# Packed input loads from two queues, a one-step leaky relu, and new instruction orders in a four-layer graph kernel

**Trace summary.** How to read it: one execution, slowest core, us unless ns; L and a number is a source line. 1 busy time by engine, 2 the same in 40 slices (tenths; PEclk the granted TensorE clock), 3 DMA queues, 4 the chain that set the end, 5 groups by cost and what they waited for, 6 DMA issues and landing times.

```text
span 151.4 us, 2865 instructions; the slowest of 8 cores (147.8 to 151.4 us)
## 1 busy us (share of the span) xinstructions
PE 134.8 (89%) x982; PEld 128.0 (85%) x982; DVE 109.2 (72%) x345; ACT 95.4 (63%) x204; POOL 95.1 (63%) x120
## 2 busy tenths in 40 slices
PE   7598499999629999999999989999999989999970
...
DVE  0033861879995497889986994796969975988772
ACT  3034635789782579958996465969968247464461
POOL 3033061767980239537899998989989969453441
PEclk9999659999975899999999999999999999999997
DMA  4589787946300000310000000000000000000242
...
DMA packets 12558, 9.50 MB, mean 63 GB/s; under 512 B 3712, under 2 KB 12288, under 8 KB 12544
## 3 DMA queue, kind: packets, MB, share of 16 engines
...
## 4 chain that ended last, share of the span: by engine, by line
PE 62%; issue 10%; DVE 7%; POOL 6%; ACT 5%; DMA 5%; SPq 2%; POOLq 0%; ACTq 0%; DVEq 0%
PE ps L974 28%; PE ps L981 14%; PE ps L962 8%; DMA wide<-in_xT 5%; PE ps L1251 3%; DVE wk_lo L691 3%; POOL feat L311 3%; PE ps L1261 2%; PE ps L1114 2%; SPq L242 2%; ACT bufa L430 1%; PE ps L1266 1%; PE ps L1220 1%; POOL wide L364 1%; POOL edge L311 1%
## 5 line engine op out<-in xcount | busy, mean ns | idle before, releaser
L317 POOL TENSOR_TENSOR sm<-sm,minus_half 128x2 f32<-128x2 f32 (+1 forms) x16 | 11.8, 738 | 12.0 <-DVE sm L728 11.9
L311 POOL TENSOR_TENSOR feat<-rest,feat 128x512 fp32r<-128x512 f32 x12 | 16.0, 1333 | 2.8 <-ACT feat L425 2.5
L311 POOL TENSOR_TENSOR feat<-wide,feat 128x512 fp32r<-128x512 f32 x4 | 5.1, 1282 | 18.7 <-ACT feat L425 18.7
L425 ACT ACTIVATE val<-ps 128x512 fp32r<-128x512 f32 x12 | 7.2, 597 | 6.9 <-PE ps L981 4.7
L974 PE MATMUL ps<-feat,edge 128*128 128x256 f32 x64 | 9.9, 301 | 1.7 <-DVE wk_lo L685 1.7
L731 DVE TENSOR_TENSOR val<-ps,val 128x512 fp32r<-128x512 f32 x12 | 8.2, 686 | 4.2 <-ACT val L425 4.0
L962 PE MATMUL ps<-wk_hi,feat 128*128 128x512 f32 x32 | 11.0, 403 | 0.2 <-DVE val L731 0.2
L974 PEld LDWEIGHTS ps<-feat,edge 128*128 128x128 f32 x64 | 9.1, 206 | 2.1 <-DVE wk_lo L685 2.0
L974 PE MATMUL ps<-val,edge 128*128 128x258 f32 x64 | 10.1, 305 | 0.4 <-issue 0.4
L962 PE MATMUL ps<-feat,qk_hi 128*128 128x256 f32 x32 | 7.3, 325 | 2.9 <-DVE val L731 2.9
L974 PEld LDWEIGHTS ps<-val,edge 128*128 128x128 f32 x64 | 9.0, 207 | 0.8 <-issue 0.7
...
## 6 DMA issues: line engine op xcount, KB each, us to landing
...
```

The source lines that it names most:

```text
L311: pool.tensor_tensor(lo, full, hi.bitcast(F32), ALU.subtract).then_inc(s[done], 1)
L317: pool.tensor_tensor(rstd[g][:, ts], veps[g][:, ts], minus_half[:, ts], ALU.pow).then_inc(s["rs"], 1)
L425: act.activation(hi, full, ACT.Copy).then_inc(s[done], 1)
```

**Old kernel.**

| before | |
|---|---|
| time, median of 3 runs | 153.61 us |
| the profiled execution's own time | 153.21 us |
| its span on the slowest core (0) | 151.4 us |
| spans of the 8 cores | 147.8 to 151.4 us |
| PE busy | 134.8 us (89%), 982 matmuls |
| DVE, ACT, POOL busy | 109.2, 95.4, 95.1 us |
| mean granted PE clock, core 0 | 0.948 |
| DMA | 9.50 MB in 12558 packets, 12288 of them under 2 KB and 3712 under 512 B |

**Reference program.**

```python
def L0(x, adj):                     # attention weighted by the adjacency
    q, k, v = x @ Wq.T + bq, x @ Wkey.T + bkey, x @ Wv.T + bv
    w = adj * exp(q @ k.T);  w = w / sum(w, 2)
    return w @ v
def L1(X, A):                       # leaky relu, K = 3 steps
    Xw = X @ Wv + bv;  sj = Xw @ aw[:d];  si = Xw @ aw[d:]
    e = leaky_relu(sj[:, None, :] + si[:, :, None] + ab, negative_slope=0.2)
    T = A * exp(e);  T = T / (sum(T, -1) + 1e-12)
    H = 0
    for k in range(3):
        H = H + X @ Wk[k] + bk[k];  X = T @ X
    return relu(H)
def L2(x, adj):                     # two hypergraph convolutions, hidden width 512
    h = layer_norm(relu(hconv(x, adj, W1, b1)), gamma, beta)
    return hconv(h, adj, W2, b2) + x
def L3(x, adj):
    agg = (adj @ x) / max(sum(adj, -1), 1e-6)
    return relu(concat([x, agg], 2) @ W.T)
for layer in (L0, L1, L2, L3):
    x = layernorm(x + layer(x, adj))
```

**Change tried.** The host lays every input out as it will stand in SBUF (partition, then all of its elements in a row), so each load is one plain copy. The bias of the query weights is a column of `Wqb`; nine small vectors are one array `cols`; the value and hop weights of the second layer are two loads. Three loads are issued from ScalarE's queue. `zs` becomes one Prelu with slope 0.2, `lk` is gone, `e1` is one Exp over both tiles. Waits on weights are split or moved to the array that is needed. The four orders are rewritten; the beginnings of the lists are shown below.

```diff
 PE_ORDER
-    warm_up:0 fold_score:0 fold_biases:0 v:01 t:0 v:2 t:1 sT:0 v:3 t:2 sT:1 pv:0 sT:2 t:3 gram:0 pv:1 gram:1 drow:0
-    fold_layer1:0 x1T:0 sT:3 pv:2 drow:1 y2:0 gram:2 siT:0 x1T:1 pv:3 y2:1 y10:0 siT:1 drow:2 sum_layer2:0 x1T:2
+    warm_up:0 fold_score:0 fold_biases:0 v:01 t:0 v:2 sT:0 t:1 v:3 t:2 sT:1 pv:0 t:3 gram:0 fold_layer1:0 pv:1
+    drow:0 sT:2 gram:1 x1T:0 sT:3 drow:1 y2:0 pv:2 siT:0 x1T:1 pv:3 gram:2 y2:1 y10:0 siT:1 drow:2 sum_layer2:0
...
 ACT_ORDER
-    xT_hi:0 value_hi:0 xT_hi:1 score_hi:0 v_hi:0 HTb:0 v_hi:1 xT_hi:2 t_hi:01 xT_hi:3 v_hi:2 eT:0 v_hi:3 pT_hi:0
-    t_hi:2 eT:1 HTb:1 layer1_hi:0 pT_hi:1 t_hi:3 G_hi:0 HTb:2 eT:2 G_hi:1 pT_hi:2 drow:0 x1:0 layer2_w1_hi:0
+    value_hi:0 xT_hi:01 score_hi:0 v_hi:0 xT_hi:2 HTb:0 t_hi:0 xT_hi:3 v_hi:12 eT:0 layer1_hi:0 t_hi:1 v_hi:3
+    pT_hi:0 t_hi:2 eT:1 HTb:1 t_hi:3 pT_hi:1 G_hi:0 HTb:2 drow:0 x1:0 adj_sum:0 eT:2 G_hi:1 x1T_hi:0 eT:3 pT_hi:2
...
 DVE_ORDER
-    start:0 bias_product:0 value_lo:0 score_col:0 HT:0 score_cols:0 HT:1 score_lo:0 binv:0 v_lo:0 HT:2 binv:1 HT:3
-    t_lo:0 v_lo:1 binv:2 v_lo:2 t_lo:1 binv:3 v_lo:3 t_lo:2 layer1_aw:0 z0:0 layer1_bias:0 stats0:0 G_lo:0 z0:1
-    dinv:0 stats0:1 layer1_lo:0 layer1_folded:0 t_lo:3 G_lo:1 dinv:1 adeg:0 x1T_lo:0 z0:2 scol:0 stats0:2 lk:0
+    start:0 bias_product:0 value_lo:0 score_col:0 score_cols:0 score_lo:0 HT:0 binv:0 v_lo:0 HT:12 binv:12 t_lo:0
+    v_lo:1 HT:3 v_lo:2 layer1_aw:0 layer1_bias:0 binv:3 t_lo:1 v_lo:3 layer1_lo:0 z0:0 stats0:0 G_lo:0 dinv:0 t_lo:2
+    z0:1 layer1_folded:0 stats0:1 t_lo:3 G_lo:1 dinv:1 adeg:0 x1T_lo:0 scol:0 z0:2 stats0:2 x1T_lo:1 y2_lo:0 G_lo:2
...
 POOL_ORDER
-    xT_lo:012 xb:0 xT_lo:3 pT:0 pT_lo:0 pT:1 xb:1 pT_lo:1 xb:2 norm0:0 pT:2 xb:3 pT_lo:2 norm0:1 pT:3 pT_lo:3 T:0
+    xT_lo:0123 xb:0 pT:0 pT_lo:0 pT:1 xb:1 pT_lo:1 norm0:0 xb:23 norm0:1 pT:23 pT_lo:23 norm0:2 T:0 T_lo:0 norm0:3
...
 @block.sync
-            weights("ld_score", (st_wk, tiles(A["Wkey"])), (st_wq, tiles(A["Wq"])), (bq_col, column(A["bq"], DT)))
-            load(xT, "xT", 0, ld_xT)
-            weights("ld_value", (st_vT, tiles(A["WvT"])))
-            weights("ld_bkey", (bk_col, column(A["bkey"], DT)))
+            packed("ld_score", flat(st_wk), "Wkey")
+            packed("ld_score", flat(st_wqb), "Wqb")
+            packed("ld_cols", cols[:, 0:LOADED], "cols")
             load(xT, "xT", 1, ld_xT)
-            load(xT, "xT", 2, ld_xT)
...
-            weights("ld_layer1", (st_aVT, tiles(A["aVT"])),
-                    (awj_col, column(A["aw"][0:D], DT)), (awi_col, column(A["aw"][D:2 * D], DT)),
-                    (abv_col, column(A["abv"], DT)), (ab_col, A["ab"].partition_broadcast(P)),
-                    (st_kw[2], tiles(A["Wk"][2])), (st_kw[1], tiles(A["Wk"][1])), (st_kw[0], tiles(A["Wk"][0])),
-                    *((st_bk[k], A["bk"][k].partition_broadcast(P)) for k in range(K)))
+            packed("ld_layer1", stage[2], "aVT_Wk0")
+            packed("ld_layer1", stage[3], "Wk12")
+            packed("ld_bk", bufb[2][:, :, :].rearrange("p t n -> p (t n)"), "bk01")
+            packed("ld_bk", bufb[3][:, 0, :], "bk2")
...
 @block.scalar
+            load_xT(0)
+            act.dma_start(st_vT.rearrange("p t n -> p (t n)"), A["WvT"]).then_inc(w["ld_value"], DMA)
+            load_xT(2)
...
             def zs(g):
-                                          ACT.Relu, bias=sj_col[g][:, t:t + 1])
+                                          ACT.Prelu, bias=sj_col[g][:, t:t + 1], alpha=0.2)
             def e1(g):
-                act.wait_ge(s["lk"], g + 1)
-                for t in range(NT):
-                    last = act.activation(E1[g][:, t, :], K1[g][:, t, :], ACT.Exp, bias=sj_fifth[g][:, t:t + 1],
-                                          scale=0.2)
+                act.wait_ge(s["zs"], g + 1)
+                last = act.activation(E1[g], E1[g], ACT.Exp)
...
 @block.vector
-            def lk(g):
-                dve.wait_ge(s["zs"], g + 1)
-                for t in range(NT):
-                    last = dve.scalar_tensor_tensor(K1[g][:, t, :].rearrange("p (b n) -> p b n", b=2),
-                                                    E1[g][:, t, :].rearrange("p (b n) -> p b n", b=2), 4.0,
-                                                    ps[g][:, :, DY:DY + P], ALU.mult, ALU.add)
-                last.then_inc(s["lk"], 1)
...
 @block.tensor
             def y10(g):
-                pe.wait_ge(s["lk"], g + 1)
+                pe.wait_ge(s["zs"], g + 1)
```

More of the change, by code:

```diff
@@ L36 @@
 PE_ORDER = """
-    warm_up:0 fold_score:0 fold_biases:0 v:01 t:0 v:2 t:1 sT:0 v:3 t:2 sT:1 pv:0 sT:2 t:3 gram:0 pv:1 gram:1 drow:0
-    fold_layer1:0 x1T:0 sT:3 pv:2 drow:1 y2:0 gram:2 siT:0 x1T:1 pv:3 y2:1 y10:0 siT:1 drow:2 sum_layer2:0 x1T:2
-    z1:0 y2:2 gram:3 siT:2 y10:1 z2:0 drow:3 z1:1 spread_layer2:0 x1T:3 y10:2 y2:3 z2:1 siT:3 z1:2 arow:0 uT:0
-    arow:1 y10:3 z2:2 arow:2 z1:3 h:0 uT:1 z2:3 arow:3 uT:2 h:1 y:0 h:2 uT:3 y:1 h:3 u2:0 y:2 u2:1 y:3 x3T:0 yb:0
-    u2:2 x3T:1 ya:0 yb:1 u2:3 ya:1 x3T:2 ag:01 yb:2 x3T:3 ya:2 ag:2 yb:3 ya:3 ag:3 ag_end:0
+    warm_up:0 fold_score:0 fold_biases:0 v:01 t:0 v:2 sT:0 t:1 v:3 t:2 sT:1 pv:0 t:3 gram:0 fold_layer1:0 pv:1
@@ L42 @@
+    drow:0 sT:2 gram:1 x1T:0 sT:3 drow:1 y2:0 pv:2 siT:0 x1T:1 pv:3 gram:2 y2:1 y10:0 siT:1 drow:2 sum_layer2:0
+    x1T:2 z1:0 y2:2 gram:3 siT:2 y10:1 z2:0 spread_layer2:0 drow:3 y10:2 x1T:3 z1:1 y2:3 arow:0 z1:2 siT:3 z2:1 uT:0
+    y10:3 z2:2 arow:12 z1:3 h:0 uT:1 z2:3 arow:3 h:1 uT:2 y:0 h:2 uT:3 y:1 h:3 u2:0 y:2 u2:1 y:3 x3T:0 yb:0 ya:0
+    u2:2 ag:0 x3T:1 u2:3 yb:1 x3T:2 ya:1 yb:2 x3T:3 ag:1 ya:2 yb:3 ag:2 ya:3 ag:3 ag_end:0
 """
 ACT_ORDER = """
-    xT_hi:0 value_hi:0 xT_hi:1 score_hi:0 v_hi:0 HTb:0 v_hi:1 xT_hi:2 t_hi:01 xT_hi:3 v_hi:2 eT:0 v_hi:3 pT_hi:0
@@ L50 @@
-    r_hi:1 aT_hi:0 r:2 yf_hi:0 u_hi:3 aT_hi:1 sq:2 r_hi:2 r:3 yf_hi:1 sq:3 r_hi:3 x3:0 x3T_hi:0 yf_hi:2 x3:1 yb_hi:0
-    yf_hi:3 x3T_hi:1 yb_hi:1 aT_hi:2 x3:2 aT_hi:3 x3T_hi:2 x3:3 x3T_hi:3 yb_hi:2 outp:0 yb_hi:3 outp:123
+    value_hi:0 xT_hi:01 score_hi:0 v_hi:0 xT_hi:2 HTb:0 t_hi:0 xT_hi:3 v_hi:12 eT:0 layer1_hi:0 t_hi:1 v_hi:3
+    pT_hi:0 t_hi:2 eT:1 HTb:1 t_hi:3 pT_hi:1 G_hi:0 HTb:2 drow:0 x1:0 adj_sum:0 eT:2 G_hi:1 x1T_hi:0 eT:3 pT_hi:2
+    drow:1 adj_sum:1 x1:1 pT_hi:3 adj_sum:2 x1T_hi:1 zs:0 y2_hi:0 e1:0 G_hi:2 layer2_w1_hi:0 T_hi:0 HTb:3 y1:0
@@ new lines @@
+    drow:2 x1:2 zs:1 x1T_hi:2 y2_hi:1 e1:1 G_hi:3 zs:2 w1_hi:0 y2_hi:2 e1:2 y1:1 layer3_hi:0 drow:3 T_hi:1 x1:3
+    adj_sum:3 x1T_hi:3 y1:2 T_hi:2 x2:0 w1_hi:1 x2_hi:0 arow:0 zs:3 y2_hi:3 e1:3 layer2_w2_hi:0 w1_hi:2 u_hi:0
+    T_hi:3 y1:3 x2:1 x2_hi:1 w1_hi:3 arow:1 r:0 u_hi:1 x2:2 x2_hi:2 sq:0 r_hi:0 r:1 arow:2 sq:1 u_hi:2 x2:3 arow:3
+    aT_hi:0 x2_hi:3 r_hi:1 r:2 u_hi:3 sq:2 r_hi:2 yf_hi:0 aT_hi:1 r:3 sq:3 yf_hi:1 r_hi:3 x3:0 x3T_hi:0 yf_hi:2
+    yb_hi:0 yf_hi:3 x3:1 aT_hi:2 x3T_hi:1 aT_hi:3 x3:2 x3T_hi:2 yb_hi:1 x3:3 x3T_hi:3 yb_hi:2 outp:0 yb_hi:3
@@ L52 @@
+    outp:123
 """
 DVE_ORDER = """
-    start:0 bias_product:0 value_lo:0 score_col:0 HT:0 score_cols:0 HT:1 score_lo:0 binv:0 v_lo:0 HT:2 binv:1 HT:3
-    t_lo:0 v_lo:1 binv:2 v_lo:2 t_lo:1 binv:3 v_lo:3 t_lo:2 layer1_aw:0 z0:0 layer1_bias:0 stats0:0 G_lo:0 z0:1
-    dinv:0 stats0:1 layer1_lo:0 layer1_folded:0 t_lo:3 G_lo:1 dinv:1 adeg:0 x1T_lo:0 z0:2 scol:0 stats0:2 lk:0
-    x1T_lo:1 y2_lo:0 z0:3 scol:1 adeg:1 G_lo:2 adeg:2 dinv:2 y0:0 stats0:3 layer2_sums:0 lk:1 x1T_lo:2
-    layer2_gamma:0 y2_lo:1 scol:2 w1:0 lk:2 G_lo:3 dinv:3 y2_lo:2 y0:1 h1:0 stats1:0 w1:1 x1T_lo:3 layer2_folded:0
@@ new lines @@
+    v_lo:1 HT:3 v_lo:2 layer1_aw:0 layer1_bias:0 binv:3 t_lo:1 v_lo:3 layer1_lo:0 z0:0 stats0:0 G_lo:0 dinv:0 t_lo:2
+    z0:1 layer1_folded:0 stats0:1 t_lo:3 G_lo:1 dinv:1 adeg:0 x1T_lo:0 scol:0 z0:2 stats0:2 x1T_lo:1 y2_lo:0 G_lo:2
+    scol:1 adeg:12 dinv:2 z0:3 stats0:3 y0:0 x1T_lo:2 layer2_sums:0 w1:0 y2_lo:1 scol:2 layer2_gamma:0 G_lo:3 dinv:3
+    y2_lo:2 y0:1 h1:0 layer2_folded:0 stats1:0 x1T_lo:3 y0:2 w1:1 scol:3 adeg:3 w1:2 y2_lo:3 h1:1 u:0 stats1:1 y0:3
+    h1:2 w1:3 stats1:2 u:1 h1:3 stats1:3 sqs:0 r_lo:0 u:2 x2b:0 sqs:1 hstat:0 r_lo:1 u:3 x2b:1 yf:0 sqs:2 hstat:1
@@ L63 @@
+    r_lo:2 yf:1 z3:0 sqs:3 stats3:0 r_lo:3 z3:1 x2b:2 hstat:23 yf:2 x3T_lo:0 yf:3 stats3:1 yb_lo:0 x2b:3 z3:2
+    stats3:2 x3T_lo:1 z3:3 stats3:3 x3T_lo:2 z4:0 yb_lo:1 x3T_lo:3 z4:1 yb_lo:23 z4:23 z4_end:0 outp:3
 """
 POOL_ORDER = """
-    xT_lo:012 xb:0 xT_lo:3 pT:0 pT_lo:0 pT:1 xb:1 pT_lo:1 xb:2 norm0:0 pT:2 xb:3 pT_lo:2 norm0:1 pT:3 pT_lo:3 T:0
-    norm0:2 layer2_w1_lo:0 T_lo:0 T:1 w1_lo:0 norm0:3 T_lo:1 T:2 norm1:0 layer3_lo:0 w1_lo:1 T_lo:2 x2_lo:0
-    layer2_w2_lo:0 T:3 w1_lo:2 T_lo:3 norm1:1 aN:0 u_lo:0 norm1:2 x2_lo:1 w1_lo:3 x2_lo:2 u_lo:1 aN:1 norm1:3 r_lo:0
@@ L68 @@
-    u_lo:2 aN:2 x2_lo:3 norm2:0 r_lo:1 aT_lo:0 u_lo:3 yf_lo:0 norm2:1 r_lo:2 aT_lo:1 yf_lo:1 r_lo:3 norm3:0 norm2:2
-    norm3:1 norm2:3 yf_lo:2 aN:3 yf_lo:3 norm3:2 aT_lo:2 norm3:3 norm4:01 aT_lo:3 norm4:23 norm4_end:0
```

(149 more changed lines are left out.)

3 lines of the change are left out of this document (2 added, 1 removed).

**After the run.** Run time went down by 6.1%.

The changed kernel takes 143.45 us (median of 4 runs, 143.03 to 144.44) beside 153.49 us before, 10.0 us less; as a ratio 0.9389, 95% interval 0.9343 to 0.9436. The profiled execution took 144.44 us; its slowest core, core 4, has a span of 142.7 us, the others 137.3 to 140.9 us. The median core of each die went from 150.7 and 149.3 us to 139.3 and 138.7 us.

What follows compares the result with a forecast made beforehand. PE was taken to bound the kernel, with gains only ahead of 50 us: gaps 8.8 us plus low clock 3.4 and 2.7 us, together 14.9 us (138.7 us). About three quarters, 11 us, was expected: 142.5 us, range 138.0 to 147.5.

Steps and rivals of the forecast that it cites:

- three quarters of 14.9 us: Expected share, 11 us, of PE's gaps ahead of 50 us (8.8 us) and low clock behind them (3.4 and 2.7 us).
- the low clock: Behind PE's longer gaps, granted clock 0.79 over 16 us and 0.62 over 7 us: at most 3.4 and 2.7 us.
- a chain that doesn't get shorter: From t through the exponential and two POOL steps to pv: unchanged length, one reason to expect only 11 us.
- gaps that move: Ahead of 50 us on PE: some of the gap moves to a later step, size not given separately.
- The wait of 1.76 us for the query bias: First long PE gap: goes with the packed bias column, 1.76 us.
- The wait of 2.88 us for the low part of v: Second long PE gap: VectorE's new list puts the score first and loads come earlier, 2.88 us.
- The last three gaps: PE waits for z0, x1 and low folded weights, 1.26, 1.22 and 1.72 us: layer-1 weights waited behind eleven loads.
- The split ahead of z0: Layer-1 weights' split now stands ahead of z0, part of closing the last three PE gaps; no size of its own.
- I count nothing for the Prelu: Prelu removes four VectorE steps, mostly off PE's path: no gain counted.
- The rival, ScalarE reloading its table at every change: Prelu and Exp share no table: up to eight reloads of 1.28 us inside the chain to z1, 157 us; slower 0.04.

**Why the prediction was right, and where its steps were not.**

The main cause of the measured 10.0 us is the new order of the four lists. With the new loads and the old lists the kernel took 155.66 us; with the new lists 143.45 us, 12.2 us less. The loads are worth nothing under the old lists (155.15 us with old loads, 155.66 with new, both with the Prelu) and 5.8 us under the new ones (149.25 against 143.45). The parts don't add up one by one: the new lists split the layer-1 weights into their high and low parts so early that only the new loads have them there. ScalarE starts that split at 19.7 to 23.3 us without a wait on any core, with the old loads at 24.2 to 28.6 us after a wait of 1.5 to 8.2 us.

- *153.6 us less about three quarters of 14.9 us gives 142.5 us, range 138 to 147.5.* Measured 143.45 us. The size was right, and so was most of the place, PE's waits ahead of 50 us and the low clock behind them: on core 1, the one compared, 11.0 of 12.7 us are won by the start of the second layer. That the two fit so closely is partly luck. The quarter was taken off for a chain that doesn't get shorter and for gaps that move; the runs show instead a term booked as a gain that was a loss, the second queue at 2.5 us, and 1.7 us won behind 50 us, where none was forecast.
- *If the gaps close, the low clock goes too.* Held: the granted clock of 28 to 52 us was 0.86 on all eight cores before and is 1.00 on seven after. The eight matmuls that took 2.07 us behind the gap, at the lower level (1.2 GHz of 2.4), take 1.20 us on core 1 now.
- *The wait of 1.76 us for the query bias goes with the packed column.* This step failed. The packed weights landed later, not sooner, and PE waited 1.5 to 3.5 us for them on the eight cores, where it had waited 1.0 to 2.3 us for the bias. The prediction priced packing and left out that three more loads now start beside them from ScalarE's queue. With all loads from one queue that wait is 1.0 us or less and the kernel takes 140.97 us, so the second queue, with the order of loads that goes with it, costs 2.5 us. The Trainium skill, page "DMA: Bandwidth & Descriptors", section "Issuing engines are not separate DMA queues", says that loads of all issuing engines run on the same 16 DMA engines and interleave; by that rule, the trace agrees: the query weights landed 3.0 to 4.2 us after their issue with one queue and 4.7 to 6.7 us with two.
- *The wait of 2.88 us for the low part of v closes, as the list puts the score first.* Held on seven cores (0.2 us at most), and the list is enough for most of it: with the new lists and the old loads 0.7 us or less remain on every core, with the old lists and the new loads up to 2.6 us. On core 4, where the weights came first (after 1.5 us), 2.24 us remain, the clock falls behind them, and that core ends last.
- *The last three gaps (at z0, x1 and the low part of the layer-1 weights) came because those weights waited behind eleven loads.* The gaps closed, but this reason was wrong for the kernel before. With the new loads and the old lists they stand at 1.26, 1.10 and 1.24 us on the slowest core (before 1.26, 1.22 and 1.72 us). They were made by the lists. The gap at the low part of the weights comes from the late split: with nothing but the split moved forward in the old lists it is gone, with nothing but the split moved back in the new ones it returns, at 1.86 us. The gaps at z0 and x1 don't depend on the split: they stay at 1.26 and 1.22 us in the first of these kernels and are absent from the second. In the old list PE goes straight from pv to gram of graph 1, which needs z0; in the new one drow of graph 0 and sT of graph 2 stand between. That this is what closed them was not tested by itself. The eleven loads would have been in the way only of an earlier split.
- *The split ahead of z0 helps.* True with the new lists, 3.5 us (146.94 us with the split put back late). With the old lists the same move costs 4.9 us (160.54 us), as PE's next step needs the t that VectorE then does behind the split.
- *I count nothing for the Prelu.* This missed: alone it made the old kernel 1.3% slower (155.15 against 153.3 us). PE has a new wait of 1.06 to 1.12 us for the degree scalars on all eight cores, and the trace shows its source. With the VectorE combination gone, a subtraction of GpSimd begins 0.2 us ahead of a VectorE step of 128x2 elements instead of behind it, and that step, on the way to the degree scalars, takes 2.2 us in place of 0.16. No run moved that subtraction, so this cause is read from the traces alone, and where the rest of the 1.3% goes is open. The rival, ScalarE reloading its table at every change, didn't happen: one load in the whole program.
